# Residual additions without the shift, smaller last groups and another tail in a two-layer sandwich kernel

**Profile.** The page is one execution under the profiler, slowest core; times in us unless marked ns, Lnnn a source line. Parts: engine busy times, 40 slices in busy tenths (PEclk is TensorE's granted clock), DMA queues, the critical chain, the costliest instruction groups (busy, mean ns, idle before and its releaser), DMA issues.

```text
span 2705.0 us, 37896 instructions
## 1 busy us (share of the span) xinstructions
PE 2557.9 (95%) x13359; PEld 2051.7 (76%) x13359; DVE 2026.2 (75%) x2883; ACT 1758.5 (65%) x3539; POOL 1061.3 (39%) x710
## 2 busy tenths in 40 slices
PE   6999999999999999999999997899989999999996
PEld 5677787787777777777777775688768888888874
DVE  4777877877877877877877879644588778787777
ACT  4767667667667667657657667997455555555554
POOL 2645645645645645645645642000421011101102
PEclk9999999999999999999999998999999999999998
DMA  5334334334434434424424423442110111101000
GB/s 170 117 100 135 115 98 136 118 96 135 119 95 139 116 94 138 119 92 139 118 92 139 118 95 98 140 117 63 72 39 1 40 40 39 40 1 39 16 1 32
DMA packets 168907, 244.07 MB, mean 90 GB/s; under 512 B 47633, under 2 KB 115345, under 8 KB 158353
## 3 DMA queue, kind: packets, MB, share of 16 engines
q1 hardware_dynamic: 168720, 241.65, 29.1%
HBM read 236.36 MB, written 5.24 MB: 89 GB/s over the span
## 4 chain that ended last, share of the span: by engine, by line
PE 75%; DVE 13%; issue 4%; POOL 4%; ACT 3%; DMA 0%; DVEq 0%; SPq 0%; POOLq 0%; ACTq 0%
PE mb L92 12%; PE mb L94 11%; PE mb L93 11%; PE bank L92 7%; PE bank L94 7%; PE bank L93 7%; PE pair L1931 3%; PE mb L589 3%; PE mb L601 3%; DVE tmp L961 2%; PE mb L611 2%; POOL uT L881 2%; DVE hs L989 2%; PE bank L1942 2%; PE mb L469 1%
## 5 line engine op out<-in xcount | busy, mean ns | idle before, releaser
L859 POOL TENSOR_TENSOR in_wl<-ring,in_wh 128x512 fp32r<-128x512 f32 x288 | 426.5, 1482 | 592.5 <-ACT in_wh L643 591.8
L92 PE MATMUL mb<-xh,in_wh 128*128 128x512 f32 x1152 | 479.2, 416 | 3.6 <-POOL in_wl L859 1.8
L961 DVE SCALAR_TENSOR_TENSOR tmp<-mb,cw,tmp 128x511 f32<-128x511 f32 (+2 forms) x480 | 357.4, 747 | 140.0 <-ACT tmp L767 128.1
L93 PE MATMUL mb<-xl,in_wh 128*128 128x512 f32 x1152 | 456.1, 396 | 0.0
L94 PE MATMUL mb<-xh,in_wl 128*128 128x512 f32 x1152 | 455.8, 396 | 0.0
L653 ACT ACTIVATE mix<-mix,msmall 128x128 f32<-128x128 f32 x1024 | 306.9, 393 | 50.2 <-DMA mix<-row_decays 50.2
L767 ACT ACTIVATE tmp<-mb,cw 128x512 f32<-128x512 f32 x160 | 124.7, 779 | 270.2 <-PE mb L94 270.2
L92 PEld LDWEIGHTS mb<-xh,in_wh 128*128 128x128 f32 x1152 | 218.0, 189 | 57.5 <-issue 14.8
L94 PEld LDWEIGHTS mb<-xh,in_wl 128*128 128x128 f32 x1152 | 217.1, 188 | 52.0
L93 PEld LDWEIGHTS mb<-xl,in_wh 128*128 128x128 f32 x1152 | 217.8, 189 | 46.7 <-issue 4.1
L2218 ACT ACTIVATE sc<-sc,nb 128x256 f32<-128x256 f32 (+1 forms) x256 | 120.4, 473 | 161.1 <-DVE nb L2059 161.1
(11 more groups left out here) (263 smaller groups left out, 5986.5 us busy)
## 6 DMA issues: line engine op xcount, KB each, us to landing
ring<-in_w_in SPq DMA_DIRECT2D x288, 256.0 KB, 3.9
mix<-row_decays SPq DMA_DIRECT2D x64, 1024.0 KB, 6.4
tmp<-exp_rows SPq DMA_DIRECT2D x96, 256.0 KB, 3.9
wraw<-in_w_out SPq DMA_DIRECT2D x64, 256.0 KB, 4.8
wqkv<-in_w_qkv SPq DMA_DIRECT2D x8, 1536.0 KB, 6.6
q<-in_codes SPq DMA_DIRECT2D x14, 768.0 KB, 6.5
am<-in_scales SPq DMA_DIRECT2D x28, 384.0 KB, 5.1
wo<-in_w_o SPq DMA_DIRECT2D x8, 1024.0 KB, 5.1
```

Source lines behind the costliest of these rows:

```text
L92: pe.matmul(out, lh, rh, start=start, stop=False)
L93: pe.matmul(out, lh, rl, start=False, stop=False)
L859: pool.tensor_tensor(wl[:, it % 2, :], ring[:, it % RING, :], plain(wh[:, it % 2, :]), ALU.subtract).then_inc(w_low, 1)
L961: ins = dve.scalar_tensor_tensor(out=tmp[:, n % TMP, a:], in0=step_bank[n % 4][:, 0:512 - a], scalar=cw[:, n, TAPS - 1 - a:TAPS - a], in1= ...
```

**Starting point.**

- median of 3 runs: 2706.49 us (2704.64 to 2707.02)
- profiled execution, its own time: 2706.73 us
- its span in the trace: 2705.0 us
- PE busy: 2557.9 us (95%)
- DVE busy: 2026.2 us (75%)
- ACT busy: 1758.5 us (65%)
- POOL busy: 1061.3 us (39%)
- mean granted TensorE clock: 0.987
- chain that ended last, by engine: PE 75%, DVE 13%, issue 4%, POOL 4%, ACT 3%

**Task.**

```python
def _layernorm(x, axis=-1, eps=1e-05):
    m = jnp.mean(x, axis=axis, keepdims=True)
    v = jnp.var(x, axis=axis, keepdims=True)
    return (x - m) / jnp.sqrt(v + eps)

x = L0_attn_x
x = x + _layernorm(mamba(_layernorm(x)))
x = x + _layernorm(nf4_ffn(_layernorm(x)))
x = x + _layernorm(window_attention(_layernorm(x)))
x = x + _layernorm(_layernorm(x) @ ternary(W).T + ternary(b))
```

**Modification.** The residual adds y times the inverse deviation alone; minus mean times inverse deviation, a number per row, is left out of x. The layer norm of the sum takes this number out with its own mean. The numbers of all residuals are summed in `total`, and the sum is added to the rows at the end. The groups of the attention's residual and of the ternary layer's are 2, 2, 2, 1, 1. The ternary products use four banks for two. From step 59 on, ScalarE copies the turned probabilities before it takes the next exponentials. The last two rows' tiles are added by VectorE.

```diff
-    def offset(self, dve, g):
-        dve.wait_ge(self.root_s, self.g0 + g + 1)
-        dve.scalar_tensor_tensor(out=self.off[:, gs], in0=self.mv[:, gs, 0], scalar=-1.0, in1=self.rs[:, gs], ...)
-    def add(self, dve, t, shifted, x_in=None):
-        dve.wait_ge(self.shifted_s, self.t0 + t + 1)
-        dve.tensor_tensor(self.x[:, t, :], self.x[:, t, :] if x_in is None else x_in, shifted, ALU.add).then_inc(self.added_s, 1)
-    def shift(self, act, t, dst, src):
-        act.wait_ge(self.offset_s, self.g0 + t // self.group + 1)
-        act.activation(dst, src, ACT.Identity, bias=self.off[:, t:t + 1], scale=self.rs[:, t:t + 1])
+    def add(self, dve, t, y, x_in=None):
+        dve.wait_ge(self.root_s, self.g0 + self.group_of[t] + 1)
+        dve.scalar_tensor_tensor(out=self.x[:, t, :], in0=y, scalar=self.rs[:, t:t + 1],
+                                 in1=self.x[:, t, :] if x_in is None else x_in, op0=ALU.mult,
+                                 op1=ALU.add).then_inc(self.added_s, 1)
+        if t == self.tiles(self.group_of[t])[0]:
+            self.offset(dve, self.group_of[t])
+    def offset(self, dve, g):
+        out, done = (self.total, self.total_s) if self.first else (self.y_off, self.offset_s)
+        dve.scalar_tensor_tensor(out=out[:, gs], in0=self.mv[:, gs, 0], scalar=-1.0, in1=self.rs[:, gs], ...)
+        if not self.first:
+            dve.wait_ge(self.offset_s, self.g0 - self.unlisted + g + 1)
+            dve.wait_ge(self.total_s, self.g0)
+            dve.tensor_tensor(self.total[:, gs], self.total[:, gs], self.y_off[:, gs], ALU.add).then_inc(self.total_s, 1)
...
-    for name, size in (("n2", BT_), ("n3", 2), ("n4", 2)):
+    for name, sizes in (("n2", (BT_, BT_)), ("n3", (2, 2, 2, 1, 1)), ("n4", (2, 2, 2, 1, 1))):
...
+    LAST_ITEMS = STEPS - BT_ - 1
...
         def tern_bank(t):
-            return bank[t % 2]
+            return bank[t % 4]
...
             def linear(t):
-                if t >= 2:
-                    pe.wait_ge(tern_y, t - 1)
+                if t >= 4:
+                    pe.wait_ge(tern_y, t - 3)
...
-            for g in (2, 3):
-                for t in n3.tiles(g):
-                    n3.turn(pe, t, n3_bank(t))
-                for t in n3.tiles(g):
-                    linear(t)
+            n3.turn(pe, 4, n3_bank(4))
+            n3.turn(pe, 5, n3_bank(5))
+            n3.turn(pe, 6, n3_bank(6))
+            linear(4)
+            linear(5)
+            n3.turn(pe, 7, n3_bank(7))
+            linear(6)
+            linear(7)
...
# VectorE
+            def centred(t):
+                dve.wait_ge(n4.mean_s, t + 1)
+                dve.tensor_scalar(acc[:, t, :], acc[:, t, :], n4.mv[:, t, 0:1], None, ALU.subtract).then_inc(n4.offset_s, 1)
+            def last_add(t):
+                ...
+                dve.scalar_tensor_tensor(out=x[:, t, :], in0=acc[:, t, :], scalar=n4.rs[:, t:t + 1], in1=x[:, t, :],
+                                         op0=ALU.mult, op1=ALU.add).then_inc(n4.total_s, 1)
...
+                if s == TAIL + 5:
+                    n3.variance(dve, 3)
+                    last_offset(0)
+            n3.variance(dve, 4)
+            n3.sum_offset(dve, 2)
+            for g in (3, 4):
+                for t in n3.tiles(g):
+                    n3.add(dve, t, acc[:, t, :])
+                    n3.sum_moments(dve, t)
+                n3.sum_variance(dve, g)
+            n3.sum_offset(dve, 3)
+            n3.low(dve, 4, xh, xl, n3_bank(4))
+            n3.low(dve, 5, xh, xl, n3_bank(5))
+            n3.sum_offset(dve, 4)
+            spread_out(2)
+            spread_out(3)
+            n4.variance(dve, 1)
+            n3.low(dve, 6, xh, xl, n3_bank(6))
+            spread_out(4)
+            last_offset(1)
+            n3.low(dve, 7, xh, xl, n3_bank(7))
+            spread_out(5)
+            n4.variance(dve, 2)
+            spread_out(6)
+            n4.variance(dve, 3)
+            last_offset(2)
+            centred(6)
+            spread_out(7)
+            n4.variance(dve, 4)
+            last_add(6)
+            centred(7)
+            last_add(7)
...
# ScalarE
-                if s + 1 < STEPS:
-                    exponential(s + 1)
-                if 0 <= s < STEPS:
-                    move(s)
+                if s >= LAST_ITEMS:
+                    if s < STEPS:
+                        move(s)
+                    if s + 1 < STEPS:
+                        exponential(s + 1)
+                else:
+                    exponential(s + 1)
+                    if s >= 0:
+                        move(s)
...
+            def whole_row(t):
+                act.wait_ge(n3.total_s, n3.g0 + n3.group_of[t] + 1)
+                act.activation(x[:, t, :], x[:, t, :], ACT.Identity, bias=total[:, t:t + 1]).then_inc(rows_s, 1)
```

More of the change, by code:

```diff
@@ L786, in _ @@
                 if q == Q - 1:
-                    for t in {2: (0, 1), 8: (2, 3)}.get(n, ()):
-                        n1.shift(act, t, acc[:, t, :], acc[:, t, :])
                     for t in {7: (0, 1)}.get(n, ()):
@@ L1251, in _ @@
                     if c == last_chunk:
-                        n1.offset(dve, 2)
                         n1_low(2)
@@ L1263, in _ @@
         n1.sum_offset(dve, 2)
-        n1.offset(dve, 3)
         n1_add(6)
@@ L1273, in mamba_block, with in_groups @@
     return acc_s, BT_ * Q
+def in_groups(*sizes):
+    return [list(range(sum(sizes[:g]), sum(sizes[:g + 1]))) for g in range(len(sizes))]
 def decode_steps():
@@ L1297 @@
 class Residual:
[L1301 to L1305, removed]
+    SIGNALS = ("moments", "mean", "variance", "root", "offset", "offsets_added", "added", "sum_moments", "sum_mean", "sum_variance", "sum_root",
+               "sum_offset", "normed", "turned", "high", "low")
@@ L1306, in __init__ @@
+    def __init__(self, k, name, ctx, x, groups, turned=True, after=None, side="left", beside=None):
+        self.k, self.x, self.groups = k, x, groups
         self.t0 = after.t0 + NT if after else 0
-        self.g0 = after.g0 + NT // after.group if after else 0
+        self.g0 = after.g0 + len(after.groups) if after else 0
+        self.group_of = {t: g for g, ts in enumerate(groups) for t in ts}
         self.sems = after.sems if after else [k.sem(f"{name}_{n}") if turned or i < 7 else None
@@ L1313, in __init__ @@
         sb = lambda n, shape: ctx.enter_context(k.nc.sbuf_tensor(f"{name}_{n}", shape, F32, side=side))
-        self.st, self.mv = sb("st", [P, NT, 6]), sb("mv", [P, NT, 2])
-        self.var, self.rs, self.off = sb("var", [P, NT]), sb("rs", [P, NT]), sb("off", [P, NT])
+        self.mv, self.rs = sb("mv", [P, NT, 2]), sb("rs", [P, NT])
+        self.st, self.var = ((after or beside).st, (after or beside).var) if after or beside else (sb("st", [P, NT, 6]),
+                                                                                                  sb("var", [P, NT]))
@@ L1317, in tiles, with span @@
+        self.off = self.var if turned else sb("off", [P, NT])
+        self.first = beside is None
+        self.total = sb("total", [P, NT]) if self.first else beside.total
+        self.unlisted = len(groups) if self.first else beside.unlisted
+        self.y_off = None if self.first else sb("y_off", [P, NT])
     def tiles(self, g):
-        return range(g * self.group, (g + 1) * self.group)
+        return self.groups[g]
+    def span(self, g):
+        return slice(self.groups[g][0], self.groups[g][-1] + 1)
@@ L1325, in variance @@
     def variance(self, dve, g):
-        ts = self.tiles(g)
+        ts, gs = self.tiles(g), self.span(g)
         for t in ts:
@@ L1331, in variance @@
         dve.wait_ge(self.mean_s, self.t0 + ts[-1] + 1)
-        gs = slice(ts[0], ts[-1] + 1)
         dve.tensor_scalar(self.var[:, gs], self.mv[:, gs, 1], EPS, None, ALU.add).then_inc(self.var_s, 1)
+    def add(self, dve, t, y, x_in=None):
[5 more added lines that the diff above has]
+            self.offset(dve, self.group_of[t])
     def offset(self, dve, g):
-        ts = self.tiles(g)
-        gs = slice(ts[0], ts[-1] + 1)
+        gs = self.span(g)
         dve.wait_ge(self.root_s, self.g0 + g + 1)
-        dve.scalar_tensor_tensor(out=self.off[:, gs], in0=self.mv[:, gs, 0], scalar=-1.0, in1=self.rs[:, gs],
-                                 op0=ALU.mult, op1=ALU.mult).then_inc(self.offset_s, 1)
-    def add(self, dve, t, shifted, x_in=None):
-        dve.wait_ge(self.shifted_s, self.t0 + t + 1)
[L1346 to L1352, removed]
+        out, done = (self.total, self.total_s) if self.first else (self.y_off, self.offset_s)
+        dve.scalar_tensor_tensor(out=out[:, gs], in0=self.mv[:, gs, 0], scalar=-1.0, in1=self.rs[:, gs], op0=ALU.mult,
+                                 op1=ALU.mult).then_inc(done, 1)
+        if not self.first:
+            dve.wait_ge(self.offset_s, self.g0 - self.unlisted + g + 1)
+            dve.wait_ge(self.total_s, self.g0)
```

(151 more changed lines are left out.)

38 lines of the change are left out of this document (2 added, 36 removed).

**Estimate beforehand.** The prediction took a VectorE, ScalarE and GpSimd chain to set the end, with TensorE waiting; 8 us there, 2 us earlier and 1 us from the swap gave 11 us off 2706.5: 2695.5 us, between 2690 and 2701.

**Effect.** Change in run time: -0.37%.

| | before | changed |
|---|---|---|
| median | 2704.76 us (8 runs, 2702.74 to 2713.46) | 2695.99 us (8 runs, 2691.31 to 2699.42) |
| ratio | | 0.9963, 95% interval 0.9951 to 0.9976 |
| profiled execution, its span | 2706.73 us, 2705.0 us | 2696.14 us, 2694.4 us |
| PE busy | 2557.9 us | 2553.5 us |
| DVE busy | 2026.2 us | 2032.0 us |

The change makes the kernel faster by 0.2 to 0.5%, about 9 us. ScalarE (ACT) has 19 us less to do and VectorE (DVE) 6 us more; neither is the saving, which lies in waits. The interval leaves room for 6.5 to 13.3 us.

A forecast was written before the change was run, and what follows sets the result against it.

The forecast's parts named there:

- That a shift by ScalarE and an addition by VectorE merge, and the wait between them goes: Late attention loop: one VectorE instruction scales and adds, removing its waits of 0.89 us, and 1.39 us in the last pair.
- 2 us from the earlier phases: First and second residual: shifts of 1.52 us and 0.79 us leave the chain; some returns as VectorE work, 2 us gained.
- Three pairs of tiles in the last attention steps, 2 us: Inside the attention loop: three pairs of residual additions gain 0.6 us each, taken as 2 us.
- The last pair of tiles split in two 1.5 us: End of attention: the last pair, split into 1 and 1 with its first deviation ready early, gains about 1.5 us.
- four banks for two 1 us: Ternary layer: TensorE waited 5.09 us for a bank; with four, the product starts after the low parts alone, 1 us earlier.
- The later interleaving of ternary products and turnings 1.5 us: Ternary layer at the end: the later interleaving should give 1.5 us more, beyond the gain from four banks.
- the last rows centred and added by VectorE 2.3 us: Kernel's tail: last ternary result's start to last addition's end takes some 4 us instead of 6.3, 2.3 us less.
- The swap of the probability copy and the exponentials 1 us: Last four attention steps: ScalarE's copy (1.06 us for two) goes before the next exponential, gaining 1 us in all.
- Two very small operations per group, 0.3 us: Changed residuals: the change adds two very small operations per group, put at 0.3 us.
- The way to the other side: Copy delays exponentials 1.06 us in each of four steps, tail gives nothing: about 2709 us; slower by over 0.2%: chance 0.02.
- The 11 us: Whole kernel: total forecast gain, 8 us from the end, 2 us from earlier phases, 1 us from the swap.

**Why the total came out as forecast, and its parts did not.**

The kernel went from 2704.8 to 2696.0 us; 2695.5 us had been forecast. The main cause of the gain is that ScalarE's shift left the lists and chains of the first two residuals: with the shift put back behind the Mamba block alone the kernel took 2699.4 us, with it back behind the Mamba and the feed-forward block 2704.2 us, no different from the kernel before (ratio 1.0, 0.9985 to 1.0016). Cut at the same instructions, the traces give 2.4 us for the first of these places and 2.7 us for the second, and 3.2 us for the end of the kernel, which is counted from the last low part of the attention's values on. That sum is 8.3 us, beside 8.8 us between the medians; the interval of that difference is 6.5 to 13.3 us, so the agreement to 0.5 us is partly chance.

- **That a shift by ScalarE and an addition by VectorE merge, and the wait between them goes.** Right. The idle times of 0.89 and 1.39 us in front of the additions in the last attention steps are zero.
- **2 us from the earlier phases.** This step failed, by the size: about 5.1 us. The forecast took the shifts that stood in the chain of waits, a pair of 1.52 us together and one of 0.79 us, and cut them down. It left out what a shift holds up behind it. ScalarE works its list in order; the shift of tiles 2 and 3 waited 2.86 us for its offset and ran for 1.5 us, and the convolution tap behind it came so late that VectorE stood 2.25 us. With the shift back, those 2.25 us were back to 0.01 us. In that stretch the chain of waits named "issue" for 9.48 us before the change and 7.06 after, and no shift. The pair of shifts that the forecast did name, ahead of the first feed-forward stage, was worth little: from VectorE's low parts for the last Mamba product to its first instruction behind that residual's last deviation 12.72 to 12.74 us passed in three traces with the shift and 12.55 or 12.56 us in three without. In the second residual both halves lost the wait in front of the addition, and the first half an offset operation of 1.22 us between the inverse deviation and the first addition: 2.0 and 0.7 us.
- **Three pairs of tiles in the last attention steps, 2 us.** Right: 1.9 us up to the last step's low part of the output, of which 0.25 us are the new order of probability copy and exponentials.
- **The last pair of tiles split in two 1.5 us, four banks for two 1 us.** Right in kind, a little large: the first ternary product of tile 4 came another 1.9 us sooner. The two were not measured apart.
- **The later interleaving of ternary products and turnings 1.5 us, the last rows centred and added by VectorE 2.3 us.** This step failed: a gain of 0.1 us and a loss of 0.7 us. TensorE did finish the ternary products sooner (9.6 us after their start instead of 12.9), but VectorE's list became the limit: 3.2 us passed between the end of the products and the start of the last result, in which VectorE finished tile 6, computed an offset in 1.19 us and centred a tile. And the end moved to GpSimd, whose additions of tiles 4 and 5 stood in its list behind the last inverse deviation and so waited for tile 7. With one of them moved ahead of it, the end came 1.7 us sooner after the last result (8.0 instead of 9.7 us, in one trace). I had followed the last tile alone and not the lists of the helpers.
- **The swap of the probability copy and the exponentials 1 us.** Too large: with the old order back the kernel took 2696.7 us, and its trace 0.25 us more up to the last step's low part of the output. VectorE's low parts stand behind an inverse that waits for the exponentials in either order.
- **Two very small operations per group, 0.3 us.** Right where GpSimd rests (0.15 and 0.16 us); beside a running GpSimd operation they took 0.56 and 1.22 us, and one 1.86 us.
- **The way to the other side** (the copy delays the exponentials by 4 us in all, and the tail is bound by VectorE's list and gives nothing) was half there: VectorE's list did bind the tail, but the copy never cost the 4 us.

So it was luck that the total was hit so closely. The end with the swap gave 3.2 us where 9 had been counted, and the earlier phases 5.1 where 2 had been counted. The 11 us were also counted off 2706.5 us, the median of three runs; over eight runs the kernel before took 2704.8 us, and this lower start made up for most of what the gain fell short. The range was fitting, the reasons for its middle only in part.

What stays open: with both shifts put back the trace kept the 3.2 us at the end, but the median was only 1.1 us below that of the kernel before, run beside it (2704.2 and 2705.4 us, some 4 us either way), so the times alone do not show the end's part. The stretch between the last Mamba group and the second residual took 272.4 to 274.1 us in three traces with the shift behind the Mamba block and 271.5 to 273.3 us in three without it. These overlap, so beyond the 0.2 us above its difference of 0.85 us between before and after is not assigned. The parts of the gain at the end, apart from the swap and GpSimd's additions, are read from the traces and were not put back one by one.

**What to carry to other kernels.**

An instruction that waits in an in-order list costs what stands behind it, not only its own length (2.25 us of VectorE's time here): ask for each place where it is taken out which instruction follows it, and who waits for that one. A gain at the end of a kernel is only as large as the next engine's list allows; write down the last ten instructions of every engine, helpers included, before a gain on the last tile's own path is counted. Work for a tile that is ready belongs ahead of a wait for a tile that is not.

**What the runs showed of the hardware.**

- An operation of VectorE on 128x2 or 128x4 numbers took 0.15 us alone and 1.2 us where GpSimd ran an elementwise operation at that time. In the changed kernel, beside GpSimd's subtraction:

```profile
1905.74 0.56 DVE L1350 SCALAR_TENSOR_TENSOR n_y_off<-n_mv,n_rs 128x4 f32<-128x4 f32 x1
1906.33 1.22 DVE L1355 TENSOR_TENSOR n_total<-n_total,n_y_off 128x4 f32<-128x4 f32 x1
...
1905.01 2.52 POOL L1768 TENSOR_TENSOR wdl<-wd,wdh 128x512 fp32r<-128x512 f32 x2
```

  and with GpSimd at rest:

```profile
1955.69 0.15 DVE L1350 SCALAR_TENSOR_TENSOR n_y_off<-n_mv,n_rs 128x4 f32<-128x4 f32 x1
1955.87 0.16 DVE L1355 TENSOR_TENSOR n_total<-n_total,n_y_off 128x4 f32<-128x4 f32 x1
```

  The Trainium skill, page "SBUF — State Buffer", section "Who interferes with whom", states that a VectorE instruction with two inputs in SBUF contends with a GpSimd instruction that reads SBUF, and that the port pair they share is an exclusive lock, so that the one that issues second is blocked. The traces agree: the first of the two ends at 1906.30, about when the first of GpSimd's two (2.52 us together from 1905.01) must end, and the second at 1907.55, when GpSimd's second ends at 1907.53. At the end of the changed kernel VectorE's last addition took 1.67 us and GpSimd's last pair 2.93 us where they overlapped; the addition before it took 0.75 us, and the pair before it 2.48 us.
- After 8.6 us without work TensorE ran its next products at its lower clock, 0.43 us from one 128x512 product to the next, and then at its higher one, 0.23 us; the levels are 1.2 and 2.4 GHz. The switch came at 1968.1 us in the trace of the changed kernel (products from 1965.1 us on) and at 1970.9 us in that of the kernel with the first shift put back (from 1965.3 us on). That made the stretch behind the second residual 5.17 us long in one trace and 6.36 us in the other, at mean granted clocks of 1.00 and 0.80.
- The point near 1600 us up to which all six kernels compute the same in nearly the same lists was reached anywhere between 1595.28 and 1603.85 us. One trace against one other says nothing on a gain of a few microseconds in the total. Cut at the same instructions, stretches that no clock change touches agreed to 0.1 us from trace to trace: the one beside the last convolutions, with the first residual in it, took 28.12, 28.12 and 28.13 us without the shift, 30.48, 30.49 and 30.49 us with it.
